# Second attention sums the halves of a head's result and projects two heads in three products; both projection stages reordered

### What is the reference?

```python
q = (x @ Wq).reshape(B, L, H, DH)      # H = 16, KV = 4, DH = 64
k = (x @ Wk).reshape(B, L, KV, DH)
v = (x @ Wv).reshape(B, L, KV, DH)
q = q * cos + _rotate_half(q) * sin
k = k * cos + _rotate_half(k) * sin
qg = q.reshape(B, L, KV, G, DH)
attn = softmax(jnp.einsum('bqkgd,bskd->bkgqs', qg, k) * DH ** -0.5, axis=-1)
out = jnp.einsum('bkgqs,bskd->bqkgd', attn, v).reshape(B, L, H * DH)
return out @ Wo
```

### What was edited?

In `attn1` ScalarE copies the low half of a head's result out of PSUM and VectorE adds it to the high half, into the lower or upper 64 partitions of a tile that two heads share. ScalarE and GpSimd split that sum, once for two heads, into `o_hi` and `o_lo`, and TensorE makes three products per 128 tokens and two heads, two on even steps and one on odd steps. In `qkv0` and `qkv1` GpSimd makes the shift of layer norm, further ahead of its use, and the other work is reordered. In `qkv0` the stores are cut differently and are waited for within `attn0`. In `attn0` two lags grow by 2 and the shift of a head comes one step later. The layout moves `out` and `v` of `qkv0` to the end of the arena.

```diff
@@ qkv0_sync
-                for c in range(8):
-                    rows = slice(c * D0 // 2, (c + 1) * D0 // 2)
-                    sp.dma_start(qk0_d[b, kind, c].rearrange("a i t -> i a t"), A.out[rows, n % 4].bitcast(F32)
-                                 ).then_inc(S[f"st{n % 4}"], 16)
+                for a in range(4):
+                    sp.dma_start(qk0_d[b, kind, :, a].rearrange("c i t -> c (i t)"),
+                                 A.out[:, n % 4, a].bitcast(F32)).then_inc(common[f"qk0_st{n % 4}"], 16)
...
-            for i in range(4):
-                sp.wait_ge(S[f"st{i}"], 128 * NG2 // 4)
-            for i in range(2):
-                sp.wait_ge(S[f"vst{i}"], 64 * NBATCH // 2)
@@ ln_shift_gpsimd (new; both projection stages)
+            pool.wait_ge(S["xn"], b)
+            ln_gpsimd(pool, S, b)
+            pool.wait_ge(S["ln_rstd"], b + 1)
+            nc.gpsimd.tensor_tensor(ln_mean[:, :], ln_mv[:, :, 0], ln_rstd[:, :], ALU.mult).then_inc(S["ln_mean"], 1)
+            pool.wait_ge(S["ln_mean"], b + 1)
+            nc.gpsimd.tensor_tensor(ln_shift[:, :], ln_mean[:, :], minus[:, :], ALU.mult).then_inc(S["ln_shift"], 1)
@@ qkv0_scalar
-                if kind == 1 and b + 1 < NBATCH:
-                    xT_hi(b + 1)
                 if kind == 0 and b:
                     v_hi(b - 1)
+                if kind == 0 and b + 1 < NBATCH:
+                    xT_hi(b + 1)
@@ attn0
-        LS0, LA0 = 8, 14
+        LS0, LA0 = 10, 16
...
+                if n == (NBATCH - 2) * H0:
+                    for i in range(4):
+                        sp.wait_ge(common[f"qk0_st{i}"], 64 * NG2 // 4)
+                    for i in range(2):
+                        sp.wait_ge(common[f"v0_st{i}"], 64 * NBATCH // 2)
...
-                if i == 2 and 1 <= n <= NH0:
+                if i == 3 and 1 <= n <= NH0:
                     read_shift(n - 1)
@@ qkv1_scalar
+            normalise(1)
...
-                if n:
-                    hi(n - 1)
-                if c == 1 and b + 1 < NBATCH:
-                    normalise(b + 1)
-                if c == 4 and b + 1 < NBATCH:
+                if c == 2 and b + 1 < NBATCH:
                     xT_hi(b + 1)
                 if c == 0 and b:
                     v_hi(b - 1)
+                if n:
+                    hi(n - 1)
+                if c == 2 and b + 2 < NBATCH:
+                    normalise(b + 2)
@@ qkv1_vector
+                if c == 1 and b:
+                    v_lo(b - 1)
+                if c == 2 and b + 1 < NBATCH:
+                    xT_lo(b + 1)
                 turn(n)
-                if c == 2 and b:
-                    v_lo(b - 1)
-                if b + 1 < NBATCH:
-                    if c == 0:
-                        moments(b + 1)
-                    if c == 1:
-                        shift(b + 1)
-                    if c == 4:
-                        xT_lo(b + 1)
...
+                if c == 0 and b + 2 < NBATCH:
+                    moments(b + 2)
@@ qkv1_tensor
-                    if c == 3 and b + 1 < NBATCH:
+                    if c == 1 and b + 1 < NBATCH:
                         transpose_x(b + 1)
@@ attn1_gpsimd
-                nc.gpsimd.tensor_copy(A.o2[D1:, at], A.o1[0:D1, at].bitcast(F32)).then_inc(S["o2_hi"], 1)
...
+                nc.gpsimd.tensor_tensor(A.o_lo[:, m % 2], A.o_sum[:, m % 2], A.o_hi[:, m % 2].bitcast(F32), ALU.subtract
+                                        ).then_inc(S["o_lo"], 1)
...
+                    if j == 0 and n >= 4 and n % 2 == 0:
+                        o_lo((n - 4) // 2)
@@ attn1_scalar
-                    nc.scalar.activation(A.o1[:, h % 2], A.o_ps[:, h % 2, :], ACT.Copy).then_inc(S["o1"], 1)
+                    nc.scalar.activation(A.o_low[D1:, h % 2], A.o_ps[D1:, h % 2, :], ACT.Copy).then_inc(S["o_low"], 1)
+                m, i = divmod(t - 4, 2 * QT1)
+                if i == 2 * QT1 - 1 and 0 <= m < NPAIR1:
...
+                    nc.scalar.activation(A.o_hi[:, m % 2], A.o_sum[:, m % 2], ACT.Copy).then_inc(S["o_hi"], 1)
@@ attn1_vector
-                h, i = divmod(t - 2, QT1)
+                h, i = divmod(t - 3, QT1)
                 if i == QT1 - 1 and 0 <= h < NH1:
...
-                    nc.vector.tensor_tensor(A.o2[0:D1, h % 2], A.o_ps[0:D1, h % 2, :], A.o1[0:D1, h % 2].bitcast(F32),
-                                            ALU.subtract).then_inc(S["o2_lo"], 1)
+                    nc.vector.tensor_tensor(A.o_sum[D1 * odd:D1 * (odd + 1), m % 2], A.o_ps[0:D1, h % 2, :],
+                                            A.o_low[D1:, h % 2], ALU.add).then_inc(S["o_sum"], 1)
@@ attn1_tensor
-                nc.tensor.matmul(A.y_ps[:, t, :], A.o1[:, n % 2, cols], A.wo1[:, h, :],
+                if lo:
...
+                    nc.tensor.matmul(A.y_ps[:, t, :], A.o_lo[:, m % 2, cols], A.wo_hi[:, h, :], start=False,
+                                     stop=h == H1 // 2 - 1, skip_group_check=True).then_inc(S["out_h"], 1)
+                    return
...
+                nc.tensor.matmul(A.y_ps[:, t, :], A.o_hi[:, m % 2, cols], A.wo_hi[:, h, :],
                                  start=h == 0 and t % 2 == 0, stop=False, skip_group_check=True)
-                last = nc.tensor.matmul(A.y_ps[:, t, :], A.o2[:, n % 2, cols], A.wo2[:, h, :],
-                                        start=False, stop=h == H1 - 1, skip_group_check=True)
-                last.then_inc(S["out_h"], 1)
+                nc.tensor.matmul(A.y_ps[:, t, :], A.o_hi[:, m % 2, cols], A.wo_lo[:, h, :],
+                                 start=False, stop=False, skip_group_check=True)
```

More of the change, by code:

```diff
@@ L103, in macaron @@
         psum = ctx.enter_context(nc.psum_tensor("psum", [P, 8, 512], F32))
-        common = {n: ctx.enter_context(nc.semaphore(n)) for n in ("consts", "x_in", "x_next", "x_rest", "out")}
+        common = {n: ctx.enter_context(nc.semaphore(n)) for n in ("consts", "x_in", "x_next", "x_rest", "out",
+                                                                       "qk0_st0", "qk0_st1", "qk0_st2", "qk0_st3",
+                                                                       "v0_st0", "v0_st1")}
         LN_SEMS = "ln_stat ln_mv ln_var ln_rstd xn"
@@ L756, in macaron @@
             wo_ps = psum[:, 5, :]
-            SEMS = ("raw tables sel w_ps w_hi w_lo " + LN_SEMS + " ln_shift xT_ps xT_hi xT_lo ab_ps by_cos by_sin"
-                    " sum hi lo v_ps v_hi v_lo st0 st1 st2 st3 vst0 vst1")
+            SEMS = ("raw tables sel w_ps w_hi w_lo " + LN_SEMS + " ln_mean ln_shift xT_ps xT_hi xT_lo ab_ps by_cos by_sin"
+                    " sum hi lo v_ps v_hi v_lo")
         NG2 = 2 * NBATCH
@@ L833, in qkv0_gpsimd @@
                                             ALU.subtract).then_inc(S["lo"], 1)
+                if n % 2 == 0 and n // 2 + 2 < NBATCH:
+                    ln_shift_gpsimd(pool, S, n // 2 + 2)
         def qkv0_scalar(act, S):
@@ L894, in moments @@
                 dve.wait_ge(S["ln_stat"], b + 1)
+                dve.wait_ge(S["ln_shift"], b)
                 for t in range(TT):
@@ L930, in qkv0_vector @@
             moments(0)
-            shift(0)
             moments(1)
@@ L943, in qkv0_vector @@
             xT_lo(0)
-            shift(1)
             dve.wait_ge(S["tables"], 2 * 16)
@@ L1052, in macaron @@
         for head in range(NH0 + 1):
-            for kind in (0, 1, 2, "m", 3):
+            for kind in (0, 1, 2, 3, "m"):
                 if kind == "m" and head:
@@ L1099, in attn0_gpsimd @@
                 n, i = divmod(g, QT0)
-                if i == 0 and 1 <= n <= NH0:
+                if i == 1 and 1 <= n <= NH0:
                     shift(n - 1)
@@ L1858, in macaron @@
             F = Layout(plain, 0, F_ELEMS)
-            wo1, wo2 = R.take(H1, D), R.take(H1, D)
+            wo_hi, wo_lo = R.take(H1 // 2, D), R.take(H1 // 2, D)
             w_hi, w_lo = R.take(KD, WQKV), R.take(KD, WQKV)
@@ L1863, in macaron @@
             v = R.take(2, KV1, TT, 2 * D1)
-            xn = F.take(TT, D)
+            xn = F.take(2, TT, D)
             cos, sin = F.take(SEQ), F.take(SEQ)
@@ L1878, in macaron @@
         NG = NGRP1 * NBATCH
-        WO_STEPS = (7, 17)
+        WO_STEP = 7
         def on_vector(n):
@@ L1906, in qkv1_sync @@
             sp.dma_start(A.sin, tables[3]).then_inc(S["tables"], 16)
[L1908 to L1913, removed]
+            sp.dma_start(A.raw_o, wo.rearrange("(m p) n -> p m n", p=P)).then_inc(S["raw_o"], 16)
             for n in range(NG):
                 b, c = divmod(n, NGRP1)
-                if n == WO_STEPS[0] + 2:
-                    sp.wait_ge(S["wo2"], 2)
-                    load_wo(1)
                 sp.wait_ge(S["lo"], n + 1)
@@ L1932, in qkv1_gpsimd @@
             A = Qkv1
-            ln_gpsimd(pool, S, 0)
+            ln_shift_gpsimd(pool, S, 0)
+            ln_shift_gpsimd(pool, S, 1)
             for n in range(NG + 1):
                 at = n % 3
-                if n % NGRP1 == 1 and n // NGRP1 + 1 < NBATCH:
```

(79 more changed lines are left out.)

59 lines of the change are left out of this document (23 added, 36 removed).

### What does the profiler show before the change?

How to read it: one execution, slowest core, us unless ns; L and a number is a source line. 1 busy time by engine, 2 the same in 40 slices (tenths; PEclk the granted TensorE clock), 3 DMA queues, 4 the chain that set the end, 5 groups by cost and what they waited for, 6 DMA issues and landing times. The chain is left out here.

```text
span 3160.6 us, 48980 instructions
## 1 busy us (share of the span) xinstructions
PE 2793.4 (88%) x16752; PEld 2339.8 (74%) x16752; DVE 2196.1 (69%) x4099; ACT 1791.6 (57%) x3498; POOL 1570.0 (50%) x1412
## 2 busy tenths in 40 slices
PE   7999987399997999993999677699999999996998
PEld 6888876256555898883888556577777877776888
DVE  6533357388885633358887587588888888886886
ACT  3444444277774444443554333588888888884554
POOL 3211148499994311142323478576666776662332
PEclk9999999699998999995999889799999999998999
DMA  5357428744431136522000366422222222201000
GB/s 182 137 214 293 164 66 192 187 97 91 92 89 60 44 154 242 213 68 82 1 0 1 132 237 262 157 69 70 71 71 71 71 69 71 71 27 56 13 20 21
DMA packets 275714, 334.16 MB, mean 106 GB/s; under 512 B 159014, under 2 KB 203302, under 8 KB 268582
## 3 DMA queue, kind: packets, MB, share of 16 engines
q1 hardware_dynamic: 263974, 236.10, 24.8%
q0 software_dynamic: 11520, 95.24, 8.1%
HBM read 215.51 MB, written 115.74 MB: 105 GB/s over the span
## 5 line engine op out<-in xcount | busy, mean ns | idle before, releaser
L141 PE MATMUL psum<-rounded 128*128 128x512 f32 (+3 forms) x1728 | 629.0, 364 | 117.1 <-DVE x L1674 32.7
L2210 POOL TENSOR_TENSOR plain<-plain 128x512 f32<-128x512 f32 x512 | 516.6, 1040 | 248.8 <-DVE plain L2263 248.8
L142 PE MATMUL psum<-rounded 128*128 128x512 f32 (+3 forms) x1728 | 610.0, 353 | 0.0
L143 PE MATMUL psum<-rounded 128*128 128x512 f32 (+3 forms) x1728 | 608.9, 352 | 0.0
L141 PEld LDWEIGHTS psum<-rounded 128*128 128x128 f32 (+1 forms) x1728 | 339.6, 197 | 161.9 <-issue 86.0
L555 DVE TENSOR_TENSOR rounded<-plain,rounded 128x512 fp32r<-128x512 f32 x272 | 187.8, 691 | 382.0 <-ACT rounded L372 374.5
L2226 ACT ACTIVATE plain<-psum,plain 128x512 f32<-128x512 f32 x512 | 353.8, 691 | 165.4 <-DVE plain L2253 165.0
L2253 DVE TENSOR_REDUCE plain<-psum 128x1 f32<-128x512 f32 x512 | 351.7, 687 | 133.3 <-PE psum L2304 119.7
L143 PEld LDWEIGHTS psum<-rounded 128*128 128x128 f32 (+1 forms) x1728 | 338.4, 196 | 34.7
L1361 POOL TENSOR_TENSOR plain<-plain 128x256 f32<-128x256 f32 (+1 forms) x132 | 157.9, 1212 | 404.1 <-DVE plain L1578 377.7
L142 PEld LDWEIGHTS psum<-rounded 128*128 128x128 f32 (+1 forms) x1728 | 339.8, 197 | 22.7
(11 more groups left out here) (217 smaller groups left out, 5982.9 us busy)
## 6 DMA issues: line engine op xcount, KB each, us to landing
rounded<-qk_d SPq DMA_DIRECT2D x640, 64.0 KB, 2.0
qk_d<-rounded SPq DMA_DIRECT2D x40, 1024.0 KB, 5.4
rounded<-qk_d SPq DMA_DIRECT2D x256, 128.0 KB, 2.6
qk_d<-rounded SPq DMA_DIRECT2D x128, 128.0 KB, 2.9
y_sorted<-plain SPq DMA_DIRECT2D x19, 512.0 KB, 3.8
plain<-x_sorted SPq DMA_DIRECT2D x18, 512.0 KB, 11.0
v_d<-rounded SPq DMA_DIRECT2D x32, 256.0 KB, 3.9
rounded<-v_d SPq DMA_DIRECT2D x64, 128.0 KB, 2.5
```

The lines of the kernel that those rows point to most:

```text
L141: nc.tensor.matmul(out_, w_hi, v_hi, start=start, stop=False)
L142: nc.tensor.matmul(out_, w_hi, v_lo, start=False, stop=False)
L143: return nc.tensor.matmul(out_, w_lo, v_hi, start=False, stop=stop)
L2210: nc.gpsimd.tensor_tensor(pr, pr, A.r_sum[:, at:at + 1].to_broadcast([P, SEQ]), ALU.mult).then_inc(S["norm"], 1)
```

### What were the times without the change?

| | before |
|---|---|
| time, median of 3 runs (lowest to highest) | 3161.0 us (3156.39 to 3164.59) |
| the profiled execution: its time, its span | 3162.35 us, 3160.6 us |
| busy share of the span: PE, PEld, DVE, ACT, POOL | 88%, 74%, 69%, 57%, 50% |
| mean granted clock of TensorE | 0.952 of full speed |
| `qkv0`: first and last shift of layer norm | 452.5 and 539.0 us |
| `attn0`: first store of a constant, last GpSimd subtraction | 599.2 and 978.0 us |
| `qkv1`: first shift of layer norm | 1757.2 us |
| `attn1`: first and last score product | 1995.7 and 2846.1 us |

### What did the forecast say?

Four stages, each with its own limit: store queue, GpSimd and VectorE (neither full) in the second projection, VectorE's chain in the second attention. 3161 - 28 - 4 - 26 + 15 = 3118 us, range 3078 to 3148.

### What happened to the run time?

Run time went up by 0.8%.

The changed kernel takes 3186.14 us (median of 4 runs, 3184.82 to 3188.74) against 3161.94 us for the kernel before beside it. The ratio is 1.008, with a 95% interval of 1.0062 to 1.0097: slower by 24 us, at the same mean granted clock (0.951 against 0.952).

A forecast was written before the change was run, and what follows sets the result against it.

The forecast's parts named there:

- TensorE does not set the pace of the second attention; VectorE's chain does: Second attention: dropping one product in four saves 31 us only if TensorE set the pace; transposes wait behind VectorE's chain.
- The chain grows by about 0.3 us, a head by up to 0.18 us; the stage by 15 us: Second attention: new sum right behind the reciprocal adds about 0.3 us, shorter projection returns 0.12 per head; stage +15 us.
- 28 us back in the first projection stage, since twelve stores replace twenty: First projection stage: twelve whole-partition stores replace twenty, their wait moves into the attention behind; -28 us.
- The first attention gains 4 us from its longer lags: First attention: lags two steps longer and shift one step later remove some stalls, the tail grows; -4 us.
- The second projection stage gains 26 us, as GpSimd's idle time shrinks by over half: Second projection stage: layer norm and transposes a batch ahead cut GpSimd's 25 us idle by over half; -26 us.
- The strongest way to slower: ScalarE's extra copy lengthens the attention's chain 0.5 us a head (+64), projection stages give only 40; 3185 us; slower: 0.05.

### Why was the prediction wrong?

The prediction gave 3118 us and 88% for faster; the kernel took 3186.14 us, and was slower by 24. The main cause of the outcome is the second attention: it lost 45.4 us from its first to its last score (850.6 to 896.0 us), more than the second projection stage (-21.9 us) and the first attention (-12.7 us) gained. The forecast was a gain of 43 us and the span grew by 22.4. Of these 65.4 us the first projection stage makes 33.5 (28 gained, forecast, against 5.5 lost), the second attention 30.4 (15 lost, forecast, against 45.4), the second projection stage 4.1 and the stretches without a term 6.1, while the first attention gained 8.7 more than forecast.

**"TensorE does not set the pace of the second attention; VectorE's chain does": right in the main.** In the kernel before, a head takes 6.65 us. Scores start 1.60 us apart in two of its four steps, where TensorE's products follow each other closely, and about 1.67 and 1.77 us apart in the two others; four steps of 1.60 us would be 6.40, so 0.25 us a head, some 31 us in all, lay beyond TensorE's own work (an estimate from these starts). The chain sets the pace in part of the steps, then, and TensorE in the rest. TensorE's projection shrank from two products of 256 columns in each step to three in two steps, 31 us in all if TensorE had set the pace. With the sum one step earlier and kept on partitions 0 to 63 (a kernel that leaves half of each head's result out) the stretch took 837.3 us, so the shorter projection and all else that changed there are worth 13 of these 31 us.

**"The chain grows by about 0.3 us, a head by up to 0.18 us; the stage by 15 us": this step failed by size.** The path from one step's scores to the transposes two steps later went from 3.87 us to 4.28 and 4.41 us in alternate heads, the attention by 45.4 us, or 0.35 us a head. The new sum was priced as the old correction, with starts 0.6 us apart, and the place beside the reciprocal at 0.3 us. The runs split the loss in two:
- The sum was put in the step that already holds the reciprocal. Moved one step earlier, or one step later, it gave back 20 or 21 us of the attention (876.1 and 875.1 us).
- The sum takes one operand from partitions 64 to 127 and writes partitions 64 to 127 in every second head, while VectorE's other operations there begin at partition 0. With the sum one step earlier, three starts around it were 0.71 to 0.72 us apart in these heads, and two in the others, where the old correction had 0.59 to 0.60. With the same sum, and ScalarE's copy before it, on partitions 0 to 63 alone the starts were 0.60 us apart, the attention took 38.8 us less (837.3 us) and the kernel 3124.99 us. Writing the sum in the other type changed nothing (876.5 us). Each of these operations of VectorE lasts 0.67 to 0.69 us in either case: what was lost is that the next one starts some 0.08 us before the last is done.

Together: -13.3 + 38.8 + 19.9 = +45.4 us. The price of the partitions was measured with the sum one step earlier; with the sum beside the reciprocal it was not measured by itself, so the split holds for the two changes made in this order. ScalarE's operations around its copy were spread as well (0.61 and 0.62 us apart against 0.47 and 0.48), and the run changed both engines at once. That VectorE's own starts carry the loss is read from the timeline: the copy had ended 0.31 us before the sum started, and VectorE was busy until 0.03 us before.

The Trainium skill has a rule for the second part, in "VectorE: DVE Perf Modes", section "Two Vector instructions with no wait between them": in its model, an instruction is held until all earlier ones have finished if an input's start quadrant (a group of 32 partitions) differs from that of the last instruction that read the same memory, or its output's from that of the last that wrote there. By that rule the sum itself is held, so is the next subtraction, and the maximum between them only in the heads whose sum is written to partitions 64 up. The trace agrees: with the sum one step earlier, behind a sum that writes partitions 64 up the maximum starts 0.72 us later and the subtraction another 0.72 us; in the changed kernel, behind one of the other half, the maximum starts 0.61 us later, and the subtraction after it another 0.70 us later.

**"28 us back in the first projection stage, since twelve stores replace twenty": wrong, the largest single miss.** The first score of the first attention came 5.5 us later by the two traces, not 28 earlier, and 5.5 to 10.6 us later over six traces with this stage. The queue's time did not go with the number of stores: twelve larger ones held it 15.3 us for the last batch, the twenty 13.8 us. With the old cut put back, and the wait still moved into the attention, the first score came at 602.2 us instead of 609.2 and the kernel took 3175.15 us, 11 us less. The moved wait had little to give, as the next stage still begins only after the last store is issued, 1.2 us behind it instead of 3.9: GpSimd's idle time at the border stayed (24.36 and 23.60 us). In a busy part of the stage the DMA engines were busy 0.90 of the time before and 0.71 after, at 220 and 212 GB/s. Why engines that are idle for more of the time do not move more was not tested. The Trainium skill, "DMA: Bandwidth & Descriptors", section "Why a DMA increments its semaphore by 16 and not by 1", says that a copy is spread over the largest number of engines up to 16 that divides the slowest dimension of both sides. By that the new stores, with a slowest dimension of 8 in DRAM, would use 8 engines, the old ones 16; the lower busy share fits, and no run here shows it engine by engine.

**"The first attention gains 4 us from its longer lags": right in direction, it gained 12.7.** No run separates the lags from the later shift.

**"The second projection stage gains 26 us, as GpSimd's idle time shrinks by over half": right.** It took 219.7 us in place of 241.6, 4 us short of the forecast, with GpSimd's work unchanged at 166 us, and in the middle of the stage GpSimd was idle 10.1 of 134.9 us where it had been 25.4 of 141.7. Which part of the new order did it was not tested.

**The strongest way to slower, ScalarE's extra copy on the chain with 3185 us: not it.** With that copy cut from 512 to 16 columns the kernel took 3186.71 us, as before the cut. The direction was that way's, the mechanism was not, and that its time is nearly the measured one is luck: it had the attention lose 64 us and the projection stages gain 40, and they lost 45.4 and gained 16.4.

### What carries over to other kernels?

Before moving a small operation of an in-order engine, follow the path from the product that starts a step to the one that waits for its result, and place the operation where that path has slack; two rare operations in one step cost 20 us here that the averages of busy time (VectorE 69% and 70%) do not show. Price an operation with its neighbours: one whose operands begin at other partitions than theirs cost here its own time and the overlap of those around it. It shows in the timeline from start to start, and not in the lengths of the operations. Do not count a store queue's time in stores: here fewer, larger ones with the same bytes took longer.

### What did the runs show of the hardware that was not expected?

- VectorE's operations of 0.67 to 0.69 us start 0.59 to 0.61 us apart, but two or three starts in a head were 0.70 to 0.72 us apart around a sum that reads from partition 64 on, the third in the heads where it also writes from there. With ScalarE's share, that was 38.8 us of 876.
- ScalarE shows the same: a copy of 64 partitions starts 0.47 us behind the operation before it and the next 0.48 us behind the copy when it works on partitions 0 to 63, and 0.61 and 0.62 us when it works on 64 to 127.
- Eight stores of 128 partitions and four of v held the queue for 15.3 us, sixteen of 16 partitions and the same four for 13.8 to 14.4 us, for the same bytes.
